# Four graph layers on one core: batch norm's passes, table writes and small preparations put beside neighbouring work

**Trace summary.** One profiled execution on the slowest core, in us unless ns is written; L12 is line 12 of the kernel. 1 busy time (PEld: TensorE's weight loads), 2 busy tenths in 40 slices (PEclk: granted clock), 3 DMA queues, 4 the chain that ended last, 5 costly groups with the idle time before them and its releaser, 6 DMA issues. The chain is left out here.

```text
span 9877.3 us, 180292 instructions
## 1 busy us (share of the span) xinstructions
PE 6940.7 (70%) x25668; PEld 5290.0 (54%) x25669; DVE 5689.7 (58%) x22975; ACT 2075.3 (21%) x8101; POOL 6853.4 (69%) x7052
## 2 busy tenths in 40 slices
PE   2676766665757888888835555555567888888885
PEld 2555555554545666666633333333345666666664
DVE  8777777776984444444455555555554444444443
ACT  4344444442110000000002222222221222222222
POOL 0677777776756777777747777777735777777772
PEclk8555555555555555555555555555565555555556
DMA  6333333333852222222212222222202333333333
GB/s 110 93 109 104 104 104 104 106 103 110 267 178 59 55 55 55 57 55 55 56 37 53 53 55 53 53 53 55 53 20 74 82 79 81 81 82 79 81 81 24
DMA packets 441030, 782.96 MB, mean 79 GB/s; under 512 B 192009, under 2 KB 220329, under 8 KB 439854
## 3 DMA queue, kind: packets, MB, share of 16 engines
q1 hardware_dynamic: 209502, 487.65, 17.3%
q0 software_dynamic: 216064, 278.76, 12.8%
q10 hardware_dynamic: 14544, 8.74, 0.5%
HBM read 634.79 MB, written 139.85 MB: 78 GB/s over the span
## 5 line engine op out<-in xcount | busy, mean ns | idle before, releaser
L1213 POOL DMA_INDIRECT arena<-node_table,idx x3328 | 3153.7, 948 | 1127.5 <-issue 819.1
L1151 PE MATMUL banks<-arena,onehot 128*128 x7040 | 2482.5, 470 | 1273.1 <-DVE onehot L1099 613.8
L1151 PEld LDWEIGHTS banks<-arena,onehot 128*128 128x128 f32 x7040 | 1756.0, 311 | 1895.5 <-issue 1687.3
L913 POOL DMA_INDIRECT sorted_edges<-arena,idx x1664 | 1625.9, 977 | 616.4 <-issue 576.5
L1334 POOL DMA_INDIRECT arena<-node_table,arena x1760 | 1660.6, 944 | 565.6 <-issue 370.9
L1099 DVE TENSOR_SCALAR onehot<-iota_row,block_base,edge_tables 128x128 f32<-128x128 f32 x3520 | 1251.6, 358 | 635.8 <-ACTq L1197 502.2
L858 PE MATMUL banks<-arena,onehot 128*128 x3520 | 1117.7, 428 | 569.7 <-DVE onehot L807 557.2
L858 PEld LDWEIGHTS banks<-arena,onehot 128*128 128x128 f32 x3520 | 882.5, 313 | 795.9 <-issue 792.0
L1107 DVE TENSOR_TENSOR arena<-arena,banks 128x65 f32 (+1 forms) x3520 | 893.7, 254 | 605.5 <-PE banks L1151 562.6
L1310 PE MATMUL banks<-arena 128*128 128x64 f32 x3520 | 1215.3, 449 | 0.0
L1305 PE MATMUL banks<-arena 128*64 128x65 f32 x3520 | 844.3, 343 | 390.1 <-ACT arena L1321 378.3
(11 more groups left out here) (288 smaller groups left out, 6194.7 us busy)
## 6 DMA issues: line engine op xcount, KB each, us to landing
arena<-sorted_edges SPq DMA_DIRECT2D x440, 524.0 KB, 4.5
arena<-in_attr_t SPq DMA_DIRECT2D x208, 512.0 KB, 3.6
arena<-row_keys SPq DMA_DIRECT2D x110, 512.0 KB, 4.9
arena<-in_attr_pairs SPq DMA_DIRECT2D x104, 512.0 KB
arena<-node_table,idx POOLq DMA_INDIRECT x3328, 2.4
arena<-node_table,arena POOLq DMA_INDIRECT x1760, 2.4
sorted_edges<-arena,idx POOLq DMA_INDIRECT x1664, 2.4
node_table<-arena SPq DMA_DIRECT2D x3, 3136.0 KB, 12.6
```

The source lines that it names most:

```text
L913: nc.gpsimd.indirect_dma_start(m.sorted, bass.IndirectOffsetOnAxis(ap=m.idx[:, j % (4 * CH):j % (4 * CH) + 1], axis=0), m.out_ring[:, slot ...
L1151: nc.tensor.matmul(to, m.onehot[:, j % 4, :], rows, start=True, stop=True).then_inc(s["summed"], 1)
L1213: nc.gpsimd.indirect_dma_start(slot(j), None, m.table, bass.IndirectOffsetOnAxis(ap=m.idx[:, j:j + 1], axis=0)).then_inc(gathered[j % 32], 16)
```

**Timings so far.**

| | before |
|---|---|
| time, median of 3 (lowest to highest) | 9899.29 us (9899.1 to 9899.61) |
| profiled execution, its own time | 9879.09 us |
| its span in the profile | 9877.3 us |
| PE busy | 6940.7 us (70%) |
| VectorE (DVE) busy | 5689.7 us (58%) |
| GpSimd (POOL) busy | 6853.4 us (69%) |
| ScalarE (ACT) busy | 2075.3 us (21%) |
| granted TensorE clock, mean | 0.523 of full speed |

**Task.**

```python
def _layernorm(x, axis=-1, eps=1e-05):
    m = jnp.mean(x, axis=axis, keepdims=True)
    v = jnp.var(x, axis=axis, keepdims=True)
    return (x - m) / jnp.sqrt(v + eps)
...
# _L0_gnn_ref
        support = x @ hamilton
        msg = edge_val[:, None] * support[edge_col]
        out = jax.ops.segment_sum(msg, edge_row, num_segments=x.shape[0])
        mean = jnp.mean(out, axis=0)
        var = jnp.mean((out - mean) ** 2, axis=0)
        y = gamma * (out - mean) * jax.lax.rsqrt(var + BN_EPS) + beta
        return jnp.tanh(y)
# _L1_gnn_ref (deg_out, deg_in: edges per node, at least 1)
        h = features * (deg_out ** (-0.5))[:, None] @ weight
        rst = jax.ops.segment_sum(h[src], dst, num_segments=n_nodes)
        rst = rst * (deg_in ** (-0.5))[:, None] + bias
# _L2_gnn_ref
        msg = jax.nn.relu(x[src] + edge_attr)
        agg = jax.ops.segment_sum(msg, dst, num_segments=x.shape[0])
        h = x + agg
        h = jax.nn.relu(h @ W1 + b1)
        return h @ W2 + b2
# _L3_gnn_ref (_bn: batch norm over all rows, with a scale and a shift)
        h = jnp.concatenate([x[col], edge_attr], axis=1)
        h = jax.nn.relu(_bn(h @ W1a, g1a, b1a))
        h = _bn(h @ W1b, g1b, b1b)
        seg = jax.ops.segment_sum(h, row, num_segments=N)
        ...
        agg = seg / jnp.maximum(cnt, 1.0)[:, None]
        h2 = jnp.concatenate([x, agg, u[batch]], axis=1)
        h2 = jax.nn.relu(_bn(h2 @ W2a, g2a, b2a))
        return _bn(h2 @ W2b, g2b, b2b)
...
    # x is 12500 x 64, src and dst hold 212500 edges sorted by dst, batch0 is all zeros
    # for each of the four layers:
    h = jnp.maximum(_layernorm(x, axis=-1), 0.0)
    x = x + layer(h, ...)
```

**Modification.**

`batch_norm` no longer touches the columns. Its statistics are taken by VectorE, chunk by chunk, in the block that forms the columns (`take_stats`), and its scale and function are applied by ScalarE when the next block copies the columns group by group. The factor of the out-degrees is multiplied into layer norm's small factors. The table in DRAM is written by groups from `node_product`, or by halves from `layer_norm`, and the result by groups from `add_columns`; `keep_table`, `scale_by_degree_out` and `store` are gone. The bias of the second layer is added in parts in the gather's loop. The semaphores that let transfers start are raised ahead of the clears. In the scatter the bucket numbers that `place` and `count` compare with are copied to PSUM bank 4, and the edge products use the three banks 5 to 7 in place of four.

```diff
@@ -471,25 +471,32 @@
                              ).then_inc(s["summed"], 1)
 
 
-def layer_norm(nc, m):
+def layer_norm(nc, m, degrees=None, table=None, copy=None):
 
     with ExitStack() as ctx:
-        s = sems(nc, "mean", "centred", "square", "variance", "rooted")
+        s = sems(nc, "mean", "centred", "square", "variance", "rooted", "degree", "normed", "kept")
         centred = m.work[:, 0:NB * D].rearrange("p (b f) -> p b f", b=NB)
         h = m.h[:, :, 0:D]
+        to = h if table is None else centred
         halves = (slice(0, NB // 2), slice(NB // 2, NB))
         wide = lambda t: t.unsqueeze(2).to_broadcast([P, NB // 2, D])
+        over, root = m.small[:, 0:NB], m.small[:, NB:2 * NB]
         block = ctx.enter_context(nc.Block())
 
         @block.vector
         def _(dve):
             v = nc.vector
+            if degrees is not None:
+                v.tensor_scalar(over, degrees[:, :], 1.0, None, ALU.max).then_inc(s["degree"], 1)
             for n, part in enumerate(halves):
                 v.tensor_reduce(m.stat[:, part], m.x[:, part, :], AX, ALU.add).then_inc(s["mean"], 1)
                 dve.wait_ge(s["mean"], 2 * n + 1)
                 v.tensor_scalar(m.stat[:, part], m.stat[:, part], -1.0 / D, None, ALU.mult).then_inc(s["mean"], 1)
                 dve.wait_ge(s["mean"], 2 * n + 2)
                 v.tensor_tensor(centred[:, part, :], m.x[:, part, :], wide(m.stat[:, part]), ALU.add).then_inc(s["centred"], 1)
+            if degrees is not None:
+                dve.wait_ge(s["degree"], 2)
+                v.reciprocal(over, root).then_inc(s["degree"], 1)
             for n, part in enumerate(halves):
                 dve.wait_ge(s["square"], n + 1)
                 v.tensor_reduce(m.stat2[:, part], h[:, part, :], AX, ALU.add).then_inc(s["variance"], 1)
@@ -499,16 +506,36 @@
                 dve.wait_ge(s["rooted"], n + 1)
                 v.reciprocal(m.stat2[:, part], m.stat[:, part]).then_inc(s["variance"], 1)
                 dve.wait_ge(s["variance"], 5 + n)
-                v.scalar_tensor_tensor(h[:, part, :], centred[:, part, :], 0.0, wide(m.stat2[:, part]), ALU.max, ALU.mult)
+                if degrees is not None:
+                    dve.wait_ge(s["degree"], 3 + n)
+                    v.tensor_tensor(m.stat2[:, part], m.stat2[:, part], over[:, part], ALU.mult).then_inc(s["degree"], 1)
+                    dve.wait_ge(s["degree"], 4 + n)
+                v.scalar_tensor_tensor(to[:, part, :], centred[:, part, :], 0.0, wide(m.stat2[:, part]), ALU.max, ALU.mult
+                                       ).then_inc(s["normed"], 1)
 
         @block.scalar
         def _(act):
+            if degrees is not None:
+                act.wait_ge(s["degree"], 1)
+                nc.scalar.activation(root, over, ACT.Sqrt).then_inc(s["degree"], 1)
             for n, part in enumerate(halves):
                 act.wait_ge(s["centred"], n + 1)
                 nc.scalar.activation(h[:, part, :], centred[:, part, :], ACT.Square).then_inc(s["square"], 1)
             for n, part in enumerate(halves):
                 act.wait_ge(s["variance"], 2 * n + 2)
                 nc.scalar.activation(m.stat[:, part], m.stat2[:, part], ACT.Sqrt).then_inc(s["rooted"], 1)
+            if copy is not None:
+                for n, part in enumerate(halves):
+                    act.wait_ge(s["normed"], n + 1)
+                    nc.scalar.activation(copy[:, part, :], to[:, part, :], ACT.Copy)
+
+        if table is not None:
+            @block.sync
+            def _(sp):
+                for n, part in enumerate(halves):
+                    sp.wait_ge(s["normed"], n + 1)
+                    sp.dma_start(table[:, part, :], to[:, part, :]).then_inc(s["kept"], 16)
+                sp.wait_ge(s["kept"], 32)
 
 
 BANKS = ((0, 4), (4, GP))
...
             in_pairs(dve, GROUPS, body)
+            if low_beyond:
+                dve.wait_ge(s["low"], 1)
+                dve.wait_ge(s["put"], after(GROUPS - 1, 2))
+                last = rows[:, (NB - 1) * D:NB * D]
+                nc.vector.tensor_scalar(last, last, low, None, ALU.add).then_inc(s["low"], 1)
+
+        if rows is not None:
+            @block.sync
+            def _(sp):
+                table = m.table.rearrange("(p b) f -> p (b f)", p=P)
+                size = 2 * GP * D
+
+                def store(at, ready):
+                    sp.wait_ge(s["put"], ready)
+                    settle(sp)
+                    sp.dma_start(table[:, bass.ds(at, size)], rows[:, bass.ds(at, size)]).then_inc(s["kept"], 16)
+
+                with sp.Fori(0, GROUPS - 1) as g:
+                    store(g * size, after(g, 2))
+                if low_beyond:
+                    sp.wait_ge(s["low"], 2)
+                store((GROUPS - 1) * size, after(GROUPS - 1, 2))
+                sp.wait_ge(s["kept"], 16 * GROUPS)
 
 
@@ -707,6 +760,16 @@
         out_i = m.out_ring.bitcast(I32).rearrange("p (s f) -> p s f", f=REC)
         half = RING // 2
         before = LAG - RING
+        numbers = m.psum[4][:, 0:BUCKETS]
+
+        bank_of = lambda n: 5 + (n % 3 if n < half - 1 else 1)
+        users = [[n for n in range(half) if bank_of(n) == 5 + b] for b in range(3)]
+
+        def since_last(n):
+
+            same = users[bank_of(n) - 5]
+            at = same.index(n)
+            return n - same[at - 1] if at else n + half - same[-1]
 
...
@@ -754,7 +817,8 @@
             v.memset(m.z_ring, 0.0).then_inc(s["blank"], 1)
             v.memset(out[:, :, D:RW], 1.0).then_inc(s["blank"], 1)
             v.memset(m.support[:, NB * D:SPARE * D], 0.0).then_inc(s["blank"], 1)
-            dve.wait_ge(s["blank"], 3)
+            v.tensor_copy(numbers, m.iota_row[:, 0:BUCKETS]).then_inc(s["blank"], 1)
+            dve.wait_ge(s["blank"], 4)
             v.sem_inc(s["cleared"], half)
             v.sem_inc(s["placed"], LAG + EARLY)
             v.sem_inc(s["counted"], LAG + EARLY + 1)
@@ -771,14 +835,14 @@
                     dve.wait_ge(s["counted"], t + LAG + EARLY + 1)
                     if j % CH == 0:
                         dve.wait_ge(s["idx"], i * CHUNKS + j // CH + 1)
-                    v.scalar_tensor_tensor(m.junk[:, j % 2, 0:BUCKETS], m.iota_row[:, 0:BUCKETS], m.bucket[:, bass.ds(t, 1)],
+                    v.scalar_tensor_tensor(m.junk[:, j % 2, 0:BUCKETS], numbers, m.bucket[:, bass.ds(t, 1)],
                                            m.counters[:, :], ALU.is_equal, ALU.mult,
                                            accum_out=m.place[:, j % (2 * CH):j % (2 * CH) + 1]).then_inc(s["placed"], 1)
 
                 def count(j):
                     t = i * RING + j
                     dve.wait_ge(s["placed"], t + LAG + EARLY + 1)
-                    v.scalar_tensor_tensor(m.counters[:, :], m.iota_row[:, 0:BUCKETS], m.bucket[:, bass.ds(t, 1)],
+                    v.scalar_tensor_tensor(m.counters[:, :], numbers, m.bucket[:, bass.ds(t, 1)],
                                            m.counters[:, :], ALU.is_equal, ALU.add).then_inc(s["counted"], 1)
 
                 def aim(c):
@@ -849,8 +913,8 @@
                         if j % CH == 0:
                             pe.wait_ge(attr_in[c % 2], i * (8 * CHUNKS) + c // 2 * 16 + 16)
 
-                        pe.wait_ge(s["row"], q - 3 + PAIRS_EARLY)
-                        nc.tensor.matmul(m.psum[4 + n % 4][:, 0:P], m.pair_ring[c % 2][:, n % 8 * P:(n % 8 + 1) * P],
+                        pe.wait_ge(s["row"], q + 1 - since_last(n) + PAIRS_EARLY)
+                        nc.tensor.matmul(m.psum[bank_of(n)][:, 0:P], m.pair_ring[c % 2][:, n % 8 * P:(n % 8 + 1) * P],
                                          m.w_pair[:, :], start=True, stop=True).then_inc(s["hid"], 1)
                     pe.wait_ge(s["onehot"], ahead(k, EARLY))
 
@@ -1124,19 +1190,27 @@
                     if j >= 2:
                         add_block(base, j - 2, blocks)
 
+            def add_bias(block_no):
+                part = flat_x[:, bass.ds(block_no * D, SHARE * D)].rearrange("p (b f) -> p b f", f=D)
+                v.tensor_tensor(part, part, m.row["l1_bias"][:, :].unsqueeze(1).to_broadcast([P, SHARE, D]), ALU.add)
+
+            if layer == 1:
+                add_bias(ROUNDS * SHARE)
             with dve.Fori(0, ROUNDS) as i:
+                if layer == 1:
+                    add_bias(i * SHARE)
                 beats(i * RING, RING, i)
             with dve.Fori(0, LAG // TAIL) as i:
                 beats(i * TAIL + TP, TAIL, None)
 
         @block.tensor
         def _(pe):
-            pe.wait_ge(s["blank"], 3)
+            pe.sem_inc(s["grammed"], 2)
+            pe.sem_inc(s["summed"], SLACK)
             if layer == 1:
                 nc.tensor.matmul(m.psum[GRAM][0:D, 0:RW], m.zero[:, 0:D], m.zero[:, 0:RW], start=True, stop=False,
                                  skip_group_check=True)
-            pe.sem_inc(s["grammed"], 2)
-            pe.sem_inc(s["summed"], SLACK)
+            pe.wait_ge(s["blank"], 3)
 
```

(219 more changed lines are left out.)

26 lines of the change are left out of this document (removed).

**Predicted.** GpSimd's indirect issues were taken to pace three of four long loops; about 97 us saved between loops plus 24 us in the scatter gave 9780 us, range 9735 to 9825.

**Effect.** The kernel now needs 1.1% less time.

| | before | after |
|---|---|---|
| time, median (lowest to highest) | 9899.19 us (9895.99 to 9899.61) | 9793.67 us (9777.78 to 9796.31) |
| span of the profiled execution | 9877.3 us | 9775.0 us |
| PE / VectorE / GpSimd / ScalarE busy | 6940.7 / 5689.7 / 6853.4 / 2075.3 us | 6948.1 / 5675.3 / 6813.4 / 2073.4 us |
| granted TensorE clock, mean | 0.523 | 0.523 |

The ratio is 0.9891 with a 95% interval of 0.9877 to 0.9905: 105.5 us less by the medians, 102.3 us by the two profiled spans. No engine is much less busy. VectorE and ScalarE do almost the same work as before; it stands beside other work instead of alone.

What follows compares the result with a forecast made beforehand.

Steps and rivals of the forecast that it cites:

- What is removed between the loops comes off the end nearly whole.: Between the long edge loops one engine or transfer works at a time, so nearly all time removed there is saved.
- three loops in which GpSimd sets the pace: In three of four long edge-tile loops, GpSimd sets the pace, taking 948 to 977 ns to issue an indirect transfer.
- the first sum: Savings from all work shortened between the long loops, about 97 us.
- Batch norm: Three batch norms: statistics (21.7 us) beside columns, scalings (16.8 us) into copies, some 6 us given back; 29 us net.
- The degree factor: Degree scaling moved into the small factors, saving 7 us.
- The store: Last store, 13.9 us after all additions, begun by groups instead, saving about 8 us.
- the bias: Bias addition moved into idle VectorE time of the loop, saving 6.5 us.
- the tables: Node table written three times, 12.6 us each: two hidden behind the product but for the last group, one halved; about 24 us.
- clears, copy and block boundaries: Clears delaying the first gathers, a copy of h and five fewer block boundaries, estimated at 22 us.
- The scatter: Bucket numbers from PSUM: issues 29 ns longer than in gathers, 48 us over 1664; half, if VectorE contention, returns 24 us.
- The way to the other side: Scatter: three banks and slower PSUM reads cost 80 ns on each of 1664 tiles, 133 us; kernel 9935 us.

**Why the prediction was right, and where it was off.**

The prediction was 9780 us with a range of 9735 to 9825; the kernel took 9793.67 us, against 9899.19 us before. The gain forecast was about 119 us, the measured one 105.5 us. The errors below all point the same way, so the forecast is not right by errors that cancel.

**The main cause.** The kernel is faster because work that stood alone between the edge passes was moved beside other work or dropped. With batch norm's part alone the kernel took 27.2 us less than before (9852.25 against 9879.48 us). With only the degree factor, the transfers by groups, the bias in the loop, the copy on another engine and the early semaphores it took 63.2 us less (9816.33 us). Together they are 90.4 of 105.5 us. The rest is the scatter's part: alone it took 14.0 us less (9865.53 us).

**"What is removed between the loops comes off the end nearly whole."** Right. The three parts, each timed without the others, make 104.4 us, and all together gave 105.5 us. The loops did not give anything back: the last pass takes 2196.7 us before and after, and the gather that took in the bias additions (14 of them, 623 ns each, 8.7 us together) 2081.2 us against 2079.6 us. VectorE has that time free there. The prediction named three loops in which GpSimd sets the pace; it does so in the last pass as well, where 103.8 us more of issuing, in a variant with more operands in SBUF, made the loop 103.8 us longer.

**The terms of the first sum.** The work between the loops was to give 97 us. Batch norm was put at 29 us and gave 28.6 us in the traces: 8.1 in layer 1 and 20.5 in the two at the end. The degree factor was put at 7 and gave 7.1 us. The store was put at 8 and gave 8.2 us. The rest was put at 6.5 for the bias, 24 for the tables and 22 for clears, copy and block boundaries, 52.5 us together, and the stretches that hold it became 12.9 + 23.0 + 13.7 = 49.6 us shorter. So 93.5 us stand against the 97 predicted. How the 49.6 us divide between transfers, clears and boundaries was not run separately. One table shows the overlap: the second layer's is written in seven parts that occupy the queue for 13.25 us, but they start while the product is still being formed, and the stretch from the product's start to the first gather fell from 39.8 to 26.9 us.

**The scatter.** The step that was off: the prediction took the scatter's issues to be 29 ns longer than the gathers', held half of that to be contention with VectorE, and put it at 24 us. The mechanism is right and the size is not. The issue fell by 9 ns, from 977 to 968 ns, and the loop of 1664 issues by 14.5 us. With the bucket numbers read from SBUF again and the three banks kept, the issue was 978 ns and the loop 2133.7 us. The trace before shows why half was too much. The median issue was 967 ns in the scatter and 944 ns in the gathers, and 967 ns again after the change: 23 of the 29 ns are in nearly every issue and not in the ones that are held up. Only the excess over the median, about 10 ns on average or 17 us in 1664 issues, could come back by freeing issues that are held. Of the 196 issues over 1.0 us before, 186 end 0.83 to 0.85 us after one of the two counting operations; after the change 36 are left and none does. What the 23 ns are was not tried; this transfer writes records to DRAM, where the gathers read rows.

**The way to the other side.** The fear was that PSUM reads and three banks in place of four would cost 80 ns per tile. The two counting operations took 321 and 315 ns with a PSUM operand against 328 and 316 ns without. With three banks and the numbers in SBUF the loop took 2133.7 us, against 2132.8 us with four banks. Neither cost showed.

**What was left out.** In layer 1 the function table for tanh is loaded three times in the new `add_columns` and was loaded once before. Two loads more at 1.28 us each are 2.6 us, and without them the gain of 8.1 us in that stretch would have been larger by about that, an estimate: from the first scaled copy to the last addition the same function took 15.0 us there and 11.6 us in the last layer, where it loads no table. Elsewhere small increases add up to 5.6 us in the traces: 2.4 in the two gather passes, 2.0 between the third layer's last gather and the fourth layer's product, 1.0 ahead of the scatter. The prediction counted 97 + 24 = 121 us; the traces show 102.3, and the missing 19 us are 9.5 in the scatter, 3.5 in the first sum and these 5.6.

**What to carry to other kernels.**

Where one engine sets the pace in long loops, look at what stands between the loops: each whole-array pass, transfer or clear that has nothing beside it counts with its full duration, and these durations add. The long loops, paced by one engine, are the place for work of the idle ones, as the bias additions showed. And where GpSimd issues indirect transfers, look at how its issue times are spread before pricing contention: here the part of the mean above the median was what VectorE's operations took, and the higher median stayed when they let go. Put one tensor of VectorE's two-tensor operations in PSUM, the long ones first, since an issue can be held for the whole length of one.

**What the runs showed of the hardware.**

VectorE operations that read two SBUF tensors lengthen GpSimd's indirect issues, and the size was not expected. In the last pass, moving three operands from PSUM to SBUF raised the mean issue from 944 to 1003 ns and the kernel to 9878.98 us, as long as before the change (9880.79 us). The operations themselves took the same time (1218 and 1220 ns for the longest), so VectorE's rows do not show the cost; only GpSimd's do.

The hold has a plain form in that trace. All 214 issues of over 1.0 us end 0.81 to 0.82 us after the end of a VectorE operation that had begun before them: 142 after the one of 0.69 us, 72 after the one of 1.22 us. An undisturbed issue lasts 0.94 us. So there is a point about 0.13 us into an issue (0.94 less 0.81, an estimate) that it does not pass while such an operation runs. Once past it the issue is free: the 75 issues in whose first 0.75 us the pair of operations began took 0.94 to 0.95 us. In the scatter before the change most long issues stand in the same way 0.83 to 0.85 us behind a counting operation, where an undisturbed issue lasts 0.97 us.

The other passes agree: no issue over 0.97 us in the last pass as the change leaves it, where each operation reads at most one SBUF tensor; means of 945 and 950 ns in the two gather passes before the change, of which the second adds 64 columns per tile from SBUF to SBUF. One group of operations that read a single SBUF tensor held issues too, more rarely: of the 36 issues over 1.0 us left in the scatter after the change, 35 end 0.83 to 0.85 us after a one-hot comparison (a TENSOR_SCALAR of 128 columns, from SBUF to SBUF).

The Trainium skill, page "SBUF — State Buffer", section "Who interferes with whom", says that a VectorE instruction with two SBUF inputs contends with a GpSimd instruction that reads SBUF, and that one with at most one SBUF input does not, outside the performance modes that use two ports. By this rule the runs agree: 944 against 1003 ns. Whether the one-hot comparisons ran in such a mode no run here shows. The same page, section "SBUF: two separate sides", calls the shared pair an exclusive lock: whoever starts first has it for the whole instruction, and the other is blocked. The trace agrees on VectorE's side, since the issues go on only from the end of the operation, whether 0.69 or 1.22 us long. It shows no such block the other way: an operation that began during an issue took its usual 0.69 or 1.22 us, and at most 0.03 us more.

ScalarE loaded its function table for tanh in each of the three passes of the loop over group pairs, 1283 ns each, although the loop uses no other function. The Trainium skill, page "ScalarE: Activation LUTs", section "What ACT_TABLE_LOAD costs", gives about 1283 ns for a load; the trace agrees with 1283 ns. Why it is repeated was not tried.
